# Key weights and first chunk ahead of the query weights' norms, in a causal attention kernel on 8 cores

**Trace summary.** One profiled execution on the slowest core, in us unless ns is written; L12 is line 12 of the kernel. 1 busy time (PEld: TensorE's weight loads), 2 busy tenths in 40 slices (PEclk: granted clock), 3 DMA queues, 4 the chain that ended last, 5 costly groups with the idle time before them and its releaser, 6 DMA issues.

```text
span 322.0 us, 12182 instructions; the slowest of 8 cores (317.6 to 322.0 us)
## 1 busy us (share of the span) xinstructions
PE 298.7 (93%) x5196; PEld 178.3 (55%) x5196; DVE 247.9 (77%) x527; ACT 214.4 (67%) x309; POOL 72.6 (23%) x190
## 2 busy tenths in 40 slices
PE   8699999999989998999999999899999998899985
PEld 8445544556655555444555445444554466677763
DVE  4986899889999999976789977888876567453342
ACT  1333433567564225699887889887999998888813
POOL 5295978412211001001200021001200221120110
PEclk9669999999999999999999999999999999999999
DMA  6915963321016000000000100000000000000000
GB/s 159 295 64 205 326 207 147 128 87 45 2 47 173 2 0 5 2 2 2 6 3 2 33 3 2 2 4 2 6 2 3 2 4 8 20 4 23 16 18 16
DMA packets 9592, 16.72 MB, mean 52 GB/s; under 512 B 1572, under 2 KB 4628, under 8 KB 9508
## 3 DMA queue, kind: packets, MB, share of 16 engines
q1 hardware_dynamic: 9236, 15.80, 15.1%
q0 software_dynamic: 160, 0.08, 0.2%
q10 hardware_dynamic: 144, 0.07, 0.1%
HBM read 8.20 MB, written 0.53 MB: 27 GB/s over the span
## 4 chain that ended last, share of the span: by engine, by line
PE 62%; DVE 20%; ACT 8%; issue 6%; DMA 2%; POOL 0%; POOLq 0%; SPq 0%; DVEq 0%; ACTq 0%
PE ctx_ps L1212 17%; DVE row_max L927 16%; PE banks L1054 12%; PE banks L1110 11%; PE banks L1149 9%; PE banks L1130 5%; ACT probs L788 3%; PE banks L1260 2%; ACT shared L788 2%; DMA values<-core_x 2%; PE banks L1094 2%; PE banks L1279 1%; DVE bn L845 1%; ACT shared L747 1%; DVE shared L988 1%
## 5 line engine op out<-in xcount | busy, mean ns | idle before, releaser
L927 DVE TENSOR_REDUCE row_max<-banks 128x1 f32<-128x512 f32 x288 | 179.5, 683 | 33.3 <-PE banks L1149 24.0
L788 ACT ACTIVATE probs<-banks,pow_out 128x1008 f32<-128x1008 f32 (+3 forms) x118 | 115.7, 1026 | 18.1 <-PE banks L1054 16.4
L1054 PE MATMUL banks<-queries,keys 64*64 64x126 f16 (+3 forms) x1856 | 62.8, 238 | 5.9 <-ACT probs L788 1.6
L1149 PE MATMUL banks<-keys,queries 64*64 64x512 f16 (+3 forms) x704 | 59.4, 357 | 4.5 <-DVE row_max L927 2.1
L1212 PE MATMUL ctx_ps<-probs,values 128*32 128x126 f32 (+3 forms) x1304 | 57.2, 307 | 0.0
L1054 PEld LDWEIGHTS banks<-queries,keys 64*64 64x64 f16 x1856 | 34.8, 106 | 38.8 <-ACT probs L788 13.4
L788 ACT ACTIVATE shared<-banks,pow_out 128x1008 f32<-128x1008 f32 (+2 forms) x46 | 47.3, 1063 | 6.8 <-PE banks L1054 6.6
L1212 PEld LDWEIGHTS ctx_ps<-probs,values 128*32 128x32 f32 x1304 | 31.6, 109 | 15.3 <-issue 8.7
L1149 PEld LDWEIGHTS banks<-keys,queries 64*64 64x64 f16 x704 | 20.0, 104 | 30.4 <-issue 12.8
L1130 PE MATMUL banks<-wvT,shared 128*128 128x256 f32 x128 | 34.5, 398 | 0.2 <-DVE row_max L927 0.2
L1110 PE MATMUL banks<-shared,wkT 128*128 128x512 f32 x64 | 33.0, 657 | 1.2 <-ACT shared L747 1.2
(11 more groups left out here) (129 smaller groups left out, 259.6 us busy)
## 6 DMA issues: line engine op xcount, KB each, us to landing
keys<-halves SPq DMA_DIRECT2D x24, 256.0 KB, 2.6
values<-core_x SPq DMA_DIRECT2D x8, 512.0 KB, 6.1
shared<-core_xqp SPq DMA_DIRECT2D x1, 640.0 KB, 10.8
queries<-ctx_sb SPq DMA_DIRECT2D x2, 288.0 KB, 2.6
shared<-core_xq SPq DMA_DIRECT2D x4, 126.0 KB
out<-shared SPq DMA_DIRECT2D x4, 126.0 KB
keys<-core_key_rows SPq DMA_DIRECT2D x12, 32.0 KB
queries<-core_query_rows SPq DMA_DIRECT2D x1, 288.0 KB, 13.4
```

The lines of the kernel that those rows point to most:

```text
L788: nc.scalar.activation(probs(step[1:])[:, :, 0:w], banks[:, first:first + 2, 0:w], ACT.Exp, scale=pow_out[:, 5:6]).then_inc(probs_ready, 1)
L927: nc.vector.reduce_max(row_max[R, g][:, e, n, c:c + 1], bank, AXX).then_inc(max_done, 1)
L1054: last = nc.tensor.matmul(out[head_rows(half, 64), e, at:at + width_of(R) - first], keys_of(g, h, e, P * kb + 64 * half, 64), by_run(queri ...
L1149: last[e] = nc.tensor.matmul(out[e][head_rows(x, 64), at:at + w], queries_of(g, x, e, slice(RS * r, RS * (r + 1))), keys_of(g, x, e, T * c ...
```

**Starting point.**

| | us |
|---|---|
| median of 3 runs | 337.23 (323.72 to 340.97) |
| profiled execution, its own time | 323.76 |
| span of its slowest core (7) | 322.0 |
| spans of the 8 cores | 317.6 to 322.0 |
| TensorE matmul busy | 298.7 (93%) |
| VectorE busy | 247.9 (77%) |
| ScalarE busy | 214.4 (67%) |
| GpSimd busy | 72.6 (23%) |

**Reference program.**

```python
def _layernorm(x, eps=1e-05):
    return (x - mean(x)) / sqrt(var(x) + eps)

n = _layernorm(x)
q, k, v = n @ wq.T, n @ wk.T, n @ wv.T          # 16 heads of 16
scores = einsum('bhqd,bhkd->bhqk', qh, kh) / sqrt(16)
scores = where(causal, scores, -10000.0)
x = x + (softmax(scores) @ vh) @ wo.T
n = _layernorm(x); prev = n shifted by one token, zeros first
xr = mu_r * n + (1 - mu_r) * prev;  xk = mu_k * n + (1 - mu_k) * prev
out = x + sigmoid(xr @ W_r.T) * (square(relu(xk @ W_k.T)) @ W_v.T)
```

**Change tried.** Two edits. The transposes of chunk 0 move in the keys' stream from behind the statistics and scaling of chunk 1 to ahead of them. And the first 26 letters of the order are set anew: the key weights' statistics, chunk 0's statistics and rstd, the key weights' scaling, chunk 0's scaling, the key weights' transposes and chunk 0's transposes stand ahead of the query weights' statistics and beta. The loads keep their order among themselves, as do the query steps.

```diff
--- before.py
+++ after.py
@@ -171,9 +171,9 @@
 
     loads = [("w_load", "wk"), ("x_load", 0), ("w_load", "wq"), ("xqp_load",), ("x_load", 1), ("w_load", "wv"), ("x_load", 2)]
     loads += [("rows_load",)] + [("x_load", j) for j in range(3, NT)]
-    keys = [("wstat", "wk"), ("stats", 0), ("rstd", 0), ("wscale", "wk"), ("first_scale",), ("wturn", "wk")] + normal(1)
+    keys = [("wstat", "wk"), ("stats", 0), ("rstd", 0), ("wscale", "wk"), ("first_scale",), ("wturn", "wk")] + turned(0) + normal(1)
     for j in range(NT):
-        keys += turned(j) + (normal(j + 2) if j + 2 < NT else []) + projected(j)
+        keys += (turned(j) if j else []) + (normal(j + 2) if j + 2 < NT else []) + projected(j)
     queries = [("wstat", "wq"), ("beta",)] + normal("q") + [("wscale", "wq"), ("wturn", "wq")] + turned("q") + projected("q")
 
     values = [("wstat", "wv"), ("wscale", "wv"), ("wturn", "wv")]
@@ -208,7 +208,7 @@
 
 
 ORDER = (
-    "lklllkkqkqkllllqqkqqkkkkklvkkkkkkqqqqqkklvqqqkklkkkkkkvkllkkkmevkkkkkkvmkekkkkkkkkmekkkkkkvkmmekkkmk",
+    "llllkkkkkkkkllqqllqqqqkkklvkkkkkkqqqqqkklvqqqkklkkkkkkvkllkkkmevkkkkkkvmkekkkkkkkkmekkkkkkvkmmekkkmk",
     "kmkmeekkkkkkkmmmkmseksemvvsmmsmppsmvkvmsemvsesvmmmsmvvmvmempspevsevmmmmpsmppsmsmkkspsmmpmspppmsmpsmv",
     "esvpmvmmvvmmvmmpmvvpvmvmmvvmmvvmvffmvmmevvfmmmmmvfvfsmsmmsfmspesmpsmmspmssvmsvpfsmspsmspsmspsmspsmsp",
     "msspmssvmmmesmspmsepsmspsmsvmesvvesmppsmpsmmpssfpmsfmffpmsfmsmfsmfmsspmsmpfmsfmsespfesfmfsmespsmspsm",
```

**Estimate beforehand.** TensorE was taken to bound the start, idling until both weights' squared norms are there. The median of 337.23 us less a gain of 1.1 gave 336.1 us, range 321 to 340 us.

**Outcome.** The edit cost 5.6% of the run time.

| | before | after |
|---|---|---|
| median of 6 runs, us | 330.48 (322.62 to 340.97) | 341.02 (339.99 to 341.88) |
| ratio | | 1.0563, 95% interval 1.0532 to 1.0593 |
| profiled execution, its own time, us | 323.76 | 341.88 |
| spans of the 8 cores, us | 317.6 to 322.0 | 319.4 to 340.1 |
| TensorE matmul busy, us | 298.7 | 317.9 |

Slower by 5.6%, where nearly no change was forecast. The ratio leaves out runs in which one half of the chip was over 1% longer than the other at a lower clock; that takes out the runs of before with such cores and keeps those of after that have them in both halves.

The account below looks back on a forecast made before the run.

Parts of the forecast that it names:

- which the change hardly touches: Whole kernel: the three times of before, between 323.72 and 340.97 us, scatter that the change leaves nearly as it is.
- the 1 us of the sum: Whole kernel: the gain of about 1.1 us at the start, taken from the median of 337.23 us to give 336.1.
- about 1 us reaches the end: Behind the start: order unchanged and TensorE 93% busy, so about 1 us of the gain lasts to the kernel's end.
- The projection from 15.31 to about 14.2: Start of the kernel: the first projection begins at about 14.2 us instead of 15.31, a gain of about 1.1 us.
- A shorter idle stretch may also spare some core the low clock, worth up to 3 us: TensorE's idling after the warm-up: shortened, it may keep some core off the lower clock, up to 3 us gained.
- Beta now waits behind the chunk's transposes, near 13.7: Start of the kernel: TensorE's beta comes later, near 13.7 us, and VectorE's query statistics wait behind it until about 14.7.
- ends near 21: GpSimd's scaling of the queries: ends near 21 us, where it had ended at 19.58.
- On core 7 TensorE wanted them only at 22.22, now near 21.2: Scaled queries on core 7: TensorE needs them near 21.2 us instead of 22.22, so nearly all of 1 us stays.
- Behind this the order is the same and TensorE stays 93% busy, so about 1 us reaches the end: After the start: unchanged order and a 93% busy TensorE carry about 1 us of gain through to the end.
- spoils the later hand-overs and costs clock again: Later beta and query chain (1.5 us): may disturb hand-overs and lower the clock, then about 344.5 us; slower: 0.03.
- 0.8 us: Cores whose clock does not fall: they reach the queries earlier, wait for GpSimd and may lose 0.8 us.

**Why the prediction was wrong.**

The prediction was 336.1 us, within 2% of before with a chance of 0.93; measured were 341.02 us and 5.6% slower.

**The main cause of the measured time.** Pairs of neighbouring cores ran at a granted TensorE clock of 0.81 for half of the kernel. In the profiled execution four cores had it, for 158 to 160 us from about 18 to 177 us, and took 337.0 to 340.1 us; the four others took 319.4 to 322.8 us in the same execution. In each of the six runs of the first comparison one to three pairs had mean clocks of 0.90 to 0.91, which is what such a stretch gives. The kernel before took 337.23 to 340.97 us in 3 of its 6 runs, by these times with such cores too, and 322.62 to 323.72 us in the others, and the 5.6% compares the changed kernel with these others. The step of the prediction that failed is its reading of the clock and of the scatter. It reckoned with two levels only, 0.50 and 1.00. It started its sum from 337.23 us, a run that the stretch had most likely lengthened, and took the three times of before, spread over 17 us, for a scatter "which the change hardly touches"; they were the sign of a third level. How many runs happen to have such a pair decided the medians, and not the 1 us of the sum.

**What brings it on.** Not shown; the counts point at the first projection of the keys, eight products of 128x512 in one burst at the full clock. The clock falls 0.6 to 1.8 us behind the end of that burst in the two profiled executions that have the stretch. With half of the products left out none of 4 executions had such a pair, with all products kept but a pause of 0.8 us between the fourth and the fifth 1 of 12, while the four sets of runs with the burst whole at the full clock (the changed kernel twice, once with TensorE's idle time filled, and the kernel before with a longer warm-up) had 16 of 22. But these counts are pooled over sets of runs made at different times. Made side by side were 2 of 6 for the changed kernel and 1 of 12 with the pause, a difference that chance can give. The kernel before, too, had such pairs in 8 of 16 there, though in its profiled execution only one core of each pair ran the burst in 3.7 us. And leaving out or splitting products also changes what comes behind. Neither the new order (the kernel before falls without it) nor the idle time behind the burst is needed: filled with matmuls, 5 of 6 executions had such a pair, and the trace has the clock falling while TensorE was busy.

**What stays open.** Whether the change makes the stretch at 0.81 more frequent. It puts the burst at the full clock on seven cores of the profiled execution, where before four cores ran it in 3.7 us and the four others in 5.8 to 6.6 us, which should matter if the burst is what brings it on. But the changed kernel run again had such a pair in 2 of 6, and the kernel before beside it in 8 of 16; in all it is 8 of 12 against 13 of 29, which chance can give. So the 5.6% is real for the runs it was measured in, but it is not shown that it belongs to the change.

**What the change costs without it.** 0.5%: run again, and taking the executions without such cores, 1.0052 (1.0031 to 1.0072), 324.5 against about 323.0 us. So here too "about 1 us reaches the end" had the wrong sign. Its steps, on core 7 of the profiled execution of that repetition:

- "The projection from 15.31 to about 14.2": right in direction, too small. It started at 13.25.
- "A shorter idle stretch may also spare some core the low clock, worth up to 3 us": it did, and the projection took 3.70 us in place of 6.64 and ended 5.0 us earlier, at 16.95.
- "Beta now waits behind the chunk's transposes, near 13.7", and GpSimd's scaling of the queries "ends near 21": right in kind. In the profile after, beta ran at 12.71, and the scaling ended at 20.7, in the repetition at 20.2.
- "On core 7 TensorE wanted them only at 22.22, now near 21.2": TensorE was done with the key projection and the query weights at 17.8, idled 2.40 us, and started the queries' transposes at 20.22. That is 2.00 us earlier than before, twice what was forecast.
- "Behind this the order is the same and TensorE stays 93% busy, so about 1 us reaches the end": this is the step that failed. The sum put a low clock behind the queries at nothing. Measured, the clock fell to 0.50 behind the idle time, the queries' transposes took 1.80 us in place of 1.04 and their first four products 3.78 us in place of 1.98, and from the queries' transposes to the start of the key projection of the next 512 tokens (chunk 1) it took 9.98 us in place of 7.12. The 2.86 us lost less the 2.00 us gained are the 0.86 us by which that projection started late, 30.20 in place of 29.34; 0.77 us of delay are left on the latest core at the end.
- The prediction named this way to end slower, "spoils the later hand-overs and costs clock again", at a chance of 0.03 and at 344.5 us, a time for which it gives no working. The mechanism happened and cost about 1.5 us; that the measured 341.02 us lies near 344.5 is chance, since the stretch at 0.81 made it.

Before the change, the cores differed. Four had the low clock in the first projection and started chunk 1's at 27.6 to 29.3 us; the four that ran the first projection in 3.7 us started it at 25.1 to 26.2 us. In the repetition of the changed kernel all eight had the low clock behind the idle time and started it at 28.2 to 30.2 us. So the cores that had been ahead lost about 3 us, for which the prediction had 0.8 us.

With a pause in the middle of the first projection the cost was gone: 1.0007 (0.9989 to 1.0026). The clock stayed at the full level through the queries' projection on seven of eight cores (its first four products took 1.98 us). The order and the late queries were the same, and TensorE still idled 1.61 us ahead of their transposes, but from there to chunk 1's projection core 7 took 7.07 us in place of 9.98; so it was mainly the clock that cost. A gain did not come of it: the latest core started chunk 1's projection at 28.43 us, 0.9 us earlier than before, and where that went is not shown.

The Trainium skill, "TensorE: Matmul & The Clock Gate", section "What's actually happening", says that the array's clock is gated by how busy the engine has lately been; the trace agrees: 1.00 through the burst, 0.50 behind 2.40 us of idling. Idling alone does not settle it: core 1 in the first profile of the changed kernel idled 2.40 us as well and ran the same four products in 1.98 us.

**What to carry to other kernels.**

A spread of the times of one kernel is a second result: look at each core's granted clock in each run before calling it noise, and count executions before blaming a change for it. Before bringing a stage forward, ask what the next stage waits for; if it is another engine's work that does not come earlier, the gain turns into idle time, and the clock can fall behind that idle time, in the next stage. When there is a wait that comes anyway, it can be worth trying to take part of it earlier, between two halves of a long burst of products: here that took back the 0.5%, and the falls to 0.81 were rarer with it (1 of 12), which is a hint and no proof.

**What the runs showed of the hardware.**

TensorE's granted clock has a third level, 0.81. Both cores of a pair (0 and 1, 2 and 3, 4 and 5, 6 and 7) had the lowered mean clock together in every execution. In the two profiled executions that have the level it came 17.3 to 18.5 us into the span and lasted 158 to 160 us, with TensorE 98% busy from 60 to 170 us on cores 2, 6 and 7; it then ended although the engine had work (147.13 of the 160 us from 180 us on, on core 7). It made a core 15 to 17 us longer than the others of its execution. The length of the stretch is not fixed: in one execution of the kernel before, of 353.26 us, two cores had mean clocks of 0.814 and 0.817, and in one of the kernel with the pause, of 350.56 us, two had 0.835 and 0.836. An estimate from these means, taking only the levels 1.00 and 0.81, gives 300 us or more at 0.81. Other work at the full clock did not bring it on: in the profile of before all eight cores ran chunk 1's eight products at 1.00 between 25 and 33 us.

The Trainium skill, "TensorE: Matmul & The Clock Gate", section "Seeing it yourself", tells of a current limit that takes a whole die to 13/16 of the clock when a third core of it starts dense matmuls, and holds it while the load lasts. The level agrees (0.81). The extent and the end do not: pairs fell and not dies (cores 4 and 5 kept theirs while 6 and 7 lost it), all eight cores ran the same burst at 1.00 in one execution and no pair fell, and in the two profiled executions the level was given back under load (in the two executions with mean clocks of 0.81 to 0.84 it may have lasted to the end). Here the measurements decide.
